# A graph network's score tiles: leaky ReLU as one ScalarE operation in place, a shorter shift, loops written out

## What was changed

The ReLU and GpSimd's addition become one ScalarE operation (`Prelu` with the slope `alpha`, and the unscaled column as bias), which works in place, as the exponential after it does. The two halves of the buffer now alternate between stages. `mask_max` adds the mask with a factor of 1 instead of `alpha`, and waits for the transposes of two stages earlier instead of the exponential of the stage before. `shifts` has two operations instead of three, and `scalars` no longer scales columns. The five loops are Python loops, so that all 14 turns are written out.

```diff
         GP = sb("GP", [P, 2 * NI * N])
-        G = GP[:, 0:NI * N].rearrange("p (r n) -> p r n", n=N)
-        Pm = GP[:, NI * N:2 * NI * N].rearrange("p (r n) -> p r n", n=N)
+        halves = [GP[:, k * NI * N:(k + 1) * NI * N].rearrange("p (r n) -> p r n", n=N) for k in range(2)]
...
-        gmax, gtop, gleaky = sb("gmax", [P, NI]), sb("gtop", [P, NI]), sb("gleaky", [P, NI])
+        gmax, low_top = sb("gmax", [P, NI]), sb("low_top", [P, NI])
...
-        fcols = {s: (sb(f"f_{s}", [P, NI, 2 * nh]), sb(f"fa_{s}", [P, NI, nh]), sb(f"fb_{s}", [P, NI, nh]))
-                 for s, nh in (("L0", 1), ("H", H), ("O1", 1), ("L3", 1))}
+        fcols = {s: sb(f"f_{s}", [P, NI, 2 * nh]) for s, nh in (("L0", 1), ("H", H), ("O1", 1), ("L3", 1))}
...
+        def scores_of(stage, n):
+
+            return halves[GROUPS.at(n, stage) % 2]
...
-            def scores(stage, n, i):
-
-                pool.wait_ge(r_ready, UNITS.at(n, (stage, i)))
-                pool.tensor_tensor(G[:, i, :], G[:, i, :], Pm[:, i, :], ALU.add).then_inc(z_ready, 1)
...
             def body(n):
                 k = kind(n)
                 a, b, pre = k in A_KINDS, k in B_KINDS, k in PRE_KINDS
-                if a:
-                    scores("H0", n, 0)
-                    scores("H0", n, 1)
-                    scores("H0", n, 2)
-                    scores("H0", n, 3)
-                    scores("H1", n, 0)
                 if b:
                     out_bias(n)
...
-            with pool.Fori(1, B - 1) as n:
+            for n in range(1, B - 1):
                 body(n)
...
-            def relu(stage, n, i):
-                alpha, (_, _, fb), h = alpha_of(stage), f_of(stage)[0], f_of(stage)[1]
-                u = UNITS.at(n, (stage, i))
-                act.wait_ge(g_ready, u)
-                if kind(n) != "pre":
-                    act.wait_ge(t_full, u - NI)
-                act.activation(Pm[:, i, :], G[:, i, :], ACT.Relu, bias=fb[:, i, h:h + 1],
-                               scale=(1 - alpha) / alpha).then_inc(r_ready, 1)
+            def leaky(stage, n, i):
+                raw, h, _ = f_of(stage)
+                S = scores_of(stage, n)
+                act.wait_ge(g_ready, UNITS.at(n, (stage, i)))
+                act.activation(S[:, i, :], S[:, i, :], ACT.Prelu, bias=raw[:, i, h:h + 1], alpha=alpha_of(stage))\
+                    .then_inc(z_ready, 1)
 
             def exp(stage, n, i):
-                s = SLOTS.index(stage)
+                s, S = SLOTS.index(stage), scores_of(stage, n)
                 act.wait_ge(z_ready, UNITS.at(n, (stage, i)))
                 if i == 0:
                     act.wait_ge(shift_ready, GROUPS.at(n, stage))
-                act.activation(Pm[:, i, :], G[:, i, :], ACT.Exp, bias=shift[:, s, i:i + 1],
+                act.activation(S[:, i, :], S[:, i, :], ACT.Exp, bias=shift[:, s, i:i + 1],
                                accum_out=row_sum[:, s, i:i + 1]).then_inc(p_ready, 1)
...
-                    relu("H0", n, 0)
-                    relu("H0", n, 1)
+                    leaky("H0", n, 0)
+                    leaky("H0", n, 1)
...
-                    mm = pe.transpose(T_bank[i % T_RING][:, j * P:(j + 1) * P], Pm[:, i, j * P:(j + 1) * P],
-                                      ident[:, :])
+                    mm = pe.transpose(T_bank[i % T_RING][:, j * P:(j + 1) * P],
+                                      scores_of(stage, n)[:, i, j * P:(j + 1) * P], ident[:, :])
...
                 u = UNITS.at(n, (stage, i))
                 if i == 0:
                     dve.wait_ge(f_row, GROUPS.at(n, stage))
-                if kind(n) != "pre":
-                    dve.wait_ge(p_ready, u - NI)
+                if u > 2 * NI:
+                    dve.wait_ge(t_full, u - 2 * NI)
                 settle(i)
-                dve.tensor_tensor_reduce(G[:, i, :], F_bank[:, :], mask[:, i, :], alpha_of(stage), -3e38,
+                dve.tensor_tensor_reduce(scores_of(stage, n)[:, i, :], F_bank[:, :], mask[:, i, :], 1.0, -3e38,
                                          ALU.add, ALU.max, gmax[:, i:i + 1]).then_inc(g_ready, 1)
 
             def shifts(stage, n):
 
-                (_, fa, _), h, _ = f_of(stage)
+                raw, h, _ = f_of(stage)
                 g = GROUPS.at(n, stage)
                 dve.wait_ge(g_ready, UNITS.at(n, (stage, NI - 1)))
-                dve.tensor_tensor(gtop[:, :], gmax[:, :], fa[:, :, h], ALU.add).then_inc(tops, 1)
-                dve.wait_ge(tops, 2 * g - 1)
-                dve.scalar_tensor_tensor(gleaky[:, :], gtop[:, :], 1 / alpha_of(stage), gtop[:, :],
-                                         ALU.mult, ALU.max).then_inc(tops, 1)
-                dve.wait_ge(tops, 2 * g)
-                dve.tensor_tensor(shift[:, SLOTS.index(stage), :], fa[:, :, h], gleaky[:, :], ALU.subtract)\
-                    .then_inc(shift_ready, 1)
+                dve.scalar_tensor_tensor(low_top[:, :], gmax[:, :], -1.0, raw[:, :, h], ALU.mult, ALU.subtract)\
+                    .then_inc(tops, 1)
+                dve.wait_ge(tops, g)
+                dve.scalar_tensor_tensor(shift[:, SLOTS.index(stage), :], low_top[:, :], alpha_of(stage),
+                                         low_top[:, :], ALU.mult, ALU.min).then_inc(shift_ready, 1)
...
             def scalars(n, s, step, stream="a"):
 
-                raw, fa, fb = fcols[s]
-                nh, alpha = WA[s][2] // 2, ALPHA.get(s, ALPHA["L1"])
+                raw, nh = fcols[s], WA[s][2] // 2
...
                 dve.wait_ge(done, tally.at(n, f"{step}_high"))
                 dve.tensor_tensor(raw[:, :, :], raw[:, :, :], F[:, :, 1, :], ALU.add).then_inc(done, 1)
-                dve.wait_ge(done, tally.at(n, f"{step}_raw"))
-                dve.tensor_scalar(fa[:, :, :], raw[:, :, 0:nh], alpha, None, ALU.mult)
-                dve.tensor_scalar(fb[:, :, :], raw[:, :, 0:nh], 1 - alpha, None, ALU.mult).then_inc(done, 1)
```

More of the change, by code:

```diff
@@ L86 @@
 ELU_UNITS = Tally(**{k: [(s, i) for s in stages_of(k) if s in ELU for i in range(NI)] for k in KINDS})
-NEXT = {"x0T", "f0", "f0_high", "f0_raw", "V0", "x0sum", "ln0"} | {f"ln0_{s}" for s in ("stats", "aggr", "var", "out")}
+NEXT = {"x0T", "f0", "f0_high", "V0", "x0sum", "ln0"} | {f"ln0_{s}" for s in ("stats", "aggr", "var", "out")}
 def in_turn(stream, *steps):
@@ L232, in graph_net_kernel @@
         x_loaded, eb_moved, EB_LOADS = sem("x_loaded"), sem("eb_moved"), 2
-        g_ready, r_ready, z_ready, p_ready = sem("g_ready"), sem("r_ready"), sem("z_ready"), sem("p_ready")
+        g_ready, z_ready, p_ready = sem("g_ready"), sem("z_ready"), sem("p_ready")
         t_full, high_done, low_done, o_full = sem("t_full"), sem("high_done"), sem("low_done"), sem("o_full")
@@ L346, in _ @@
             body(0)
-            with sp.Fori(1, B - 1) as n:
+            for n in range(1, B - 1):
                 body(n)
@@ L414, in body @@
                 a, b, pre = k in A_KINDS, k in B_KINDS, k in PRE_KINDS
-                if a:
-                    scores("H0", n, 0)
-                    scores("H0", n, 1)
-                    scores("H0", n, 2)
-                    scores("H0", n, 3)
-                    scores("H1", n, 0)
                 if b:
                     out_bias(n)
-                if a:
-                    scores("H1", n, 1)
-                if b:
                     hidden_low(n, 0)
-                if a:
-                    scores("H1", n, 2)
-                if b:
                     hidden_low(n, 1)
-                if a:
-                    scores("H1", n, 3)
-                if b:
                     rstd_b("ln1", n)
-                if a:
-                    scores("H2", n, 0)
-                if b:
                     times_gamma(n)
[L439 to L443, removed]
                     rstd_b("ln1o", n)
                     message_bias(n)
[L446 to L454, removed]
-                    rstd_b("ln2", n)
[L456 to L463, removed]
+                    rstd_b("ln2", n)
                 if a:
                     plus_beta(n)
-                    scores("O1", n, 0)
-                    scores("O1", n, 1)
                 if pre:
                     rstd_a("ln0", n)
-                if a:
-                    scores("O1", n, 2)
-                    scores("O1", n, 3)
                 if b:
@@ L611, in body @@
                 if a:
-                    relu("H0", n, 2)
+                    leaky("H0", n, 2)
                     v_head(n, 0, 0)
-                    relu("H0", n, 3)
+                    leaky("H0", n, 3)
                 if b:
@@ L625, in body @@
                     high("H0", n, 0)
-                    relu("H1", n, 0)
+                    leaky("H1", n, 0)
                     exp("H0", n, 3)
@@ L631, in body @@
                     high("H0", n, 1)
-                    relu("H1", n, 1)
+                    leaky("H1", n, 1)
                     v_head(n, 1, 0)
@@ L640, in body @@
                     v_head(n, 1, 1)
```

(52 more changed lines are left out.)

## The computation

```python
Wh = jnp.einsum('bnf,hfo->bhno', x, W)
f1 = jnp.einsum('bhno,ho->bhn', Wh, a[:, :O])
f2 = jnp.einsum('bhno,ho->bhn', Wh, a[:, O:])
e = f1[:, :, :, None] + f2[:, :, None, :]
e = jnp.where(e > 0, e, LEAKY_ALPHA * e)
e = jnp.where(adj[None, None] > 0, e, NEG_INF)
attn = jax.nn.softmax(e, axis=-1)
return jnp.einsum('bhnm,bhmo->bhno', attn, Wh)
```

## The kernel as it stood

| | before |
|---|---|
| median of 3 runs (lowest to highest) | 2172.04 us (2169.98 to 2173.15) |
| span of the profiled execution | 2172.8 us |
| TensorE matmul busy | 1939.9 us, 89% |
| VectorE busy | 1791.0 us, 82% |
| ScalarE busy | 1403.7 us, 65% |
| GpSimd busy | 864.4 us, 40% |
| mean granted TensorE clock | 0.964 |
| chain that ended last | TensorE 74%, VectorE 16%, issue 7%, ScalarE 2% |

### Profiler output for the unedited kernel

How to read it: one execution, slowest core, us unless ns; L and a number is a source line. 1 busy time by engine, 2 the same in 40 slices (tenths; PEclk the granted TensorE clock), 3 DMA queues, 4 the chain that set the end, 5 groups by cost and what they waited for, 6 DMA issues and landing times.

```text
span 2172.8 us, 46500 instructions
## 1 busy us (share of the span) xinstructions
PE 1939.9 (89%) x15384; PEld 1854.0 (85%) x15384; DVE 1791.0 (82%) x4746; ACT 1403.7 (65%) x3011; POOL 864.4 (40%) x635
## 2 busy tenths in 40 slices
PE   3799999999999999999999999999989999999856
PEld 2788989889888988998898899889889988998855
DVE  7668978798887988888798888879888888988744
ACT  2567767577666757766575776757577675767522
POOL 2224344344434434443443443434344443434321
PEclk9889999999999999999999999999999999999977
DMA  4000000000000000000000000000000000000000
GB/s 135 11 1 11 2 22 2 22 1 2 22 2 22 2 22 1 2 22 1 22 2 22 2 2 22 1 22 2 16 7 2 22 1 22 2 4 8 1 10 10
DMA packets 22749, 27.32 MB, mean 13 GB/s; under 512 B 1072, under 2 KB 21424, under 8 KB 22320
## 3 DMA queue, kind: packets, MB, share of 16 engines
q1 hardware_dynamic: 22448, 23.60, 3.4%
HBM read 15.21 MB, written 8.39 MB: 11 GB/s over the span
## 4 chain that ended last, share of the span: by engine, by line
PE 74%; DVE 16%; issue 7%; ACT 2%; DMA 0%; POOL 0%; DVEq 0%; SPq 0%; POOLq 0%; ACTq 0%
PE bank L800 48%; PE bank L844 7%; PE bank L905 4%; PE bank L920 4%; PE bank L1017 3%; PE bank L970 3%; DVE work L1444 2%; DVE PT_low L1326 2%; PE bank L869 2%; DVE bn_b L1422 2%; PE bank L834 2%; DVE gtop L1305 1%; DVE gleaky L1307 1%; DVE deg_b L1241 1%; DVE work L1467 1%
## 5 line engine op out<-in xcount | busy, mean ns | idle before, releaser
L371 POOL TENSOR_TENSOR GP<-GP 128x512 f32<-128x512 f32 x448 | 581.2, 1313 | 735.1 <-ACT GP L511 735.0
L800 PE MATMUL bank<-VH_high,PT_high 128*128 128x256 f32 x1280 | 391.2, 306 | 69.4 <-DVE PT_low L1326 69.0
L519 ACT ACTIVATE GP<-GP,shift 128x512 f32<-128x512 f32 x448 | 324.5, 725 | 129.2 <-DVE shift L1310 99.6
L1326 DVE TENSOR_TENSOR PT_low<-bank,PT_high 128x512 fp32r<-128x512 f32 x448 | 304.2, 684 | 85.5 <-ACT PT_high L527 85.4
L800 PE MATMUL bank<-VH_low,PT_high 128*128 128x256 f32 x1280 | 373.1, 292 | 0.0
L800 PE MATMUL bank<-VH_high,PT_low 128*128 128x256 f32 x1280 | 371.3, 290 | 0.0
L527 ACT ACTIVATE PT_high<-bank 128x512 fp32r<-128x512 f32 x448 | 266.3, 598 | 131.8 <-PE bank L844 128.5
L1297 DVE CUSTOM_DVE_ANT_0 GP<-bank,mask 128x512 f32<-128x512 f32 x448 | 298.4, 686 | 28.2 <-issue 14.3
L800 PEld LDWEIGHTS bank<-VH_high,PT_high 128*128 128x128 f32 x1280 | 255.1, 199 | 77.7 <-issue 67.9
L844 PE MATMUL bank<-ident,GP 128*128 128x128 f32 x1792 | 267.0, 277 | 24.0 <-issue 20.6
L800 PEld LDWEIGHTS bank<-VH_low,PT_high 128*128 128x128 f32 x1280 | 255.5, 200 | 0.0
(11 more groups left out here) (181 smaller groups left out, 5741.6 us busy)
## 6 DMA issues: line engine op xcount, KB each, us to landing
work<-in_x SPq DMA_DIRECT2D x16, 512.0 KB, 5.1
out_x<-work SPq DMA_DIRECT2D x16, 512.0 KB, 3.7
work<-in_adj SPq DMA_DIRECT2D x1, 1024.0 KB, 5.5
GP<-in_L_gnn_W_heads SPq DMA_DIRECT2D x2, 512.0 KB, 6.9
work<-in_L_gnn_a_heads SPq DMA_DIRECT2D x1, 1024.0 KB, 9.3
GP<-in_L_gnn_W_out SPq DMA_DIRECT2D x1, 1024.0 KB, 11.2
work<-in_L_gnn_W SPq DMA_DIRECT2D x1, 512.0 KB, 12.0
work<-in_L_gnn_w SPq DMA_DIRECT2D x2, 256.0 KB, 8.8
```

What stands on the lines that cost most here:

```text
L371: pool.tensor_tensor(G[:, i, :], G[:, i, :], Pm[:, i, :], ALU.add).then_inc(z_ready, 1)
L519: act.activation(Pm[:, i, :], G[:, i, :], ACT.Exp, bias=shift[:, s, i:i + 1], accum_out=row_sum[:, s, i:i + 1]).then_inc(p_ready, 1)
L800: mm = pe.matmul(dst, left(a), right(b), start=first and m == 0, stop=last and m == 2)
L1326: dve.tensor_tensor(PT[1][:, i % T_RING, :, :], T_bank[i % T_RING][:, :].rearrange("p (j n) -> p j n", n=P), PT[0][:, i % T_RING, :, :].bi ...
```

## Forecast, written ahead of the run

TensorE, busy for 89% of the span, was taken to bound the kernel; 2172 - 60 (score path) - 40 (loops' turns) - 10 (clock) = 2062 us, predicted as 2060 us, between 2010 and 2112 us.

## Timing with the edit

Run time went down by 7.1%.

The kernel after takes 2019.45 us (2019.16 to 2020.75, 4 runs) against 2172.60 us beside it. The ratio is 0.9295, with a 95% interval from 0.9282 to 0.9308: about 153 us less. The forecast was 2060 us, between 2010 and 2112 us.

What follows compares the result with a forecast made beforehand.

Steps and rivals of the forecast that it cites:

- the loops' turns: At each turn of the loop VectorE stood still for 3.1 us; writing the loops out saves 40 us over 13 turns.
- the score path: Without GpSimd's 448 additions VectorE's small operations shrink and its backlog empties, so TensorE waits 60 us less.
- the clock: Shorter TensorE waits should let its clock, mean 0.964, rise, for about 10 us more.
- about 180 us of VectorE: Fewer, cheaper shift operations and no scaled columns take about 150 + 30 us from VectorE's 1791 us.
- the shift fall from 188 to 37 us: VectorE's small 128x4 operations: two for three, at about 165 ns each, take some 37 us instead of 188.
- The normalisation's output: VectorE's normalisation output, which TensorE waits for, should get cheaper too; no size given.
- The way to the other side: ScalarE loads a table at some 600 Prelu/Exp alternations, grows by some 770 us; time about 2400 us; slower 0.08.

## Afterwards

### Why the prediction was right, and which term was too small

**The main cause.** The larger part of the gain, 84 of 153 us, is VectorE's shift and what GpSimd did to it. With 448 GpSimd additions put back that nothing waits for, and the shift formed in three operations, the kernel took 2103.85 us; without both it takes 2019.45 us. The additions alone cost 46 us (2065.37), the third operation alone 17 us (2036.43), together more than the sum. The additions harm by being there: beside one a VectorE operation on 128x4 took 1.18 us, without it 0.16 us, and four normalisation outputs 2.36 us, without it 1.39 us. Behind them stands the low part of the exponentials that TensorE waits for. That the additions delay GpSimd's other work is not the reason: VectorE waited 21.5 us for GpSimd's factor of the normalisation with them and 21.3 us without.

The Trainium skill, "SBUF — State Buffer", section "Who interferes with whom", says that a VectorE instruction with two SBUF inputs, or in a mode that uses both ports, contends with a GpSimd instruction that reads SBUF, and that the later one blocks fully. The trace agrees: three such operations in a row took 1.95, 1.18 and 1.18 us and ended within 0.03 us of GpSimd's, which had each begun before them, while the split of a PSUM bank (128x512, one SBUF input) takes 684 ns before and 685 after.

**The loops.** The forecast was 40 us for the loops' turns. Written out alone they took the kernel from 2174.5 to 2127.40 us, 47 us. That the 40 us came so close is luck in part: TensorE's idle time fell by 33 us (232.9 to 200.2), and 17 us went from its busy time, most of it by the clock (below). At one turn of the loop in the kernel before TensorE waited 1.7 us for nothing that the profile shows and 1.2 us more for VectorE, whose instruction queue had stood still for 3.1 us. The Trainium skill, "Runtime: NRT & Kernel Launch", section "Instruction fetch mechanics", says that a taken branch to code outside the loaded pages waits for a fetch. The trace fits that, without showing the fetch as the releaser: the two instruction queues moved 3.72 MB before (2.52 + 1.20) and 2.71 MB with the loops written out (2.08 + 0.63).

**The score path and the clock.** The forecast was 60 us from the score path, all of it TensorE's idle time, and 10 us from the clock. Beside the loops' 47 us the change gave 106 us (153 - 47). The 60 us were right: from the kernel with its loops written out to the kernel after, TensorE's idle time fell from 200.2 to 140.5 us, though the forecast had not worked its 60 us out, so that the close hit is luck in part. The term that was mis-sized is the 10 us, the only one for TensorE's busy time: with the same work that fell by 63 us, 17 with the loops and 46 with the rest of the change. Part of it is the clock: behind a stall of 3.3 us in each turn the granted clock averaged 0.66 over 5 us, a mixture of the 1.2 and 2.4 GHz levels (0.50 in the middle), and 30 matmuls ran there; behind the corresponding stall, of 0.9 us, the kernel after ran 41 at the full clock. An estimate from the granted clock in windows of 1 us (the busy time in each, times the missing share of the clock) gives for 13 turns 29 us lost before, 15 us with the loops written out, and none after. The other 20 of the 49 us by which the busy time of these turns fell are probably waits too short to be shown, though no run singles them out: matmul rows of 0.28 us begin every 0.12 us and so overlap, and a short hold before one then lies inside busy time. With the three-operation shift alone 12 of 14.5 us in these turns lay in busy rows at the full clock.

**VectorE's time.** The forecast that about 180 us of VectorE would go came to 186 us (1791.0 to 1605.0), in part by luck. The forecast let the shift fall from 188 to 37 us; it fell to 63 us, because the first of its two operations is still held in head H2, to 1.98 us, beside GpSimd's multiplication by gamma (585 ns on average over the heads). The normalisation's output made up for it with some 40 us that the forecast had not counted. That it gets cheaper was expected, without a size (569 to 529 ns in the one stream, 859 to 411 in the other); TensorE's wait for it did not shrink (44.6 to 49.6 us).

**The way to the other side.** A table load at each change from Prelu to Exp did not come: both traces have one load, and ScalarE is busy for 1390.4 us after 1403.7.

**Open.** The kernel with additions and long shift put back is still 24 us faster than the kernel before with its loops written out. Between these two lie the link through GpSimd between ReLU and exponential, the second buffer, and the scaled columns; they were not tried apart. Beside the additions and the long shift they were worth 24 us together; what the link gave alone stays open. (Beside these runs the kernel before took 2174.5 us, so that the parts, 47, 84 and 24 us, make 155 us and not 153.)

### What to carry to other kernels

An engine with time to spare is not free if its operations hold up those of the engine that feeds the bottleneck: compare one small operation's minimum and mean, and look whether it ends when the neighbour's does. Where TensorE is the limit, count its waits and then add what the lowered clock behind them and the short holds inside its busy time cost; here these were 63 us beside 92. A short operation in front of every stage can cost nearly its full length each time, even if no wait names it: 112 of 0.17 us, 19 us together, cost 17 us.

### What was not expected of the hardware

The small operations were not slowed by a factor but held until GpSimd's operation ended: in the stretches shown a 128x4 operation took 0.16 us or 1.18 us or 1.95 us, by what GpSimd was doing. Behind a stall of 3.3 us the granted clock fell (0.66 over 5 us), while stalls of 0.9 and 1.6 us in each turn of the kernel after left it at 1.00. With the additions put back it fell as far (0.66 over 5 us) behind a stall of only 1.9 us, which came 1.7 us after one of 0.7 us.
